# Gated LoRA MLP and LoRA linear in split float32: four of W_down's eleven chunks as one two-by-two block product with seven multiplications

### Which function is being tuned?

```python
# part 1: gated MLP with per-sequence LoRA, F = 1376, rank 16, scale 0.5
gate = x @ W_gate.T + 0.5 * (x @ A_gate[i].T) @ B_gate[i].T
up   = x @ W_up.T   + 0.5 * (x @ A_up[i].T)   @ B_up[i].T
act  = silu(gate) * up
x = x + act @ W_down.T + 0.5 * (act @ A_down[i].T) @ B_down[i].T
# part 2: linear with per-sequence LoRA, 512 -> 512, rank 32, scale 0.5
x = x + (x @ W.T + 0.5 * (x @ A[l]) @ B_w.T)
```

### What was edited?

The chunks 8, 6, 9 and 7 of W_down leave the ring. They form one two-by-two block product: the two output halves (tiles 0 and 1, tiles 2 and 3) by the two halves of the inner dimension (chunks 8 and 6, chunks 9 and 7), times the two token halves. It is computed with seven block products of 12 matmuls each (`down_product`), from four mixes of the activations (`act_mix_of`), four sums of weight blocks (`down_sum`), and four partial results that VectorE adds into x (`keep_in_x`). The other six full chunks stream through the ring for tiles 0 and 1 only; their columns for tiles 2 and 3 are loaded again later (`load_low`), each rounded into a place of its own, tile 2 (`low_step`) running after the seven products and tile 3 as before at the end. The loads for tiles 0 and 1 are issued ahead of B_down's. W of the last linear and x are loaded at other points, the last linear's blocks are rounded later, and its adapter product waits for `x1_ready` 5 instead of 3. The diff, cut:

```diff
-        order = [0] + list(range(2, FC))
+
+
+        firsts, seconds = (8, 6), (9, 7)
+        order = [0, 2, 3, 4, 5, FC - 1]
...
+        ring_hi, ring_lo = [[w[:, i * PAIR:(i + 1) * PAIR] for i in range(2)] for w in (w_hi, w_lo)]
+        PLACES = PAIR * 2 + TOK
+        down_at = {A11: PLACES, A12: PLACES + 3 * H, S1: PLACES + H, S2: PLACES + 2 * H, S3: 0, S4: PLACES, A22: PLACES + H}
+        down_order = [A11, A12, S1, S2, S3, S4, A22]
+        low_at = [PLACES + 2 * H, PLACES + 2 * H + P] + [i * P for i in range(len(order) - 2)]
+        low_hi, low_lo = [[w[:, at:at + P] for at in low_at] for w in (w_hi, w_lo)]
+        w_last_hi, w_last_lo = [w[:, PLACES + 2 * H + PAIR:].rearrange("p (i c) -> p i c", c=P) for w in (w_hi, w_lo)]
...
+            sp.wait_ge(down_lo_ready, len(order))
+            sp.dma_start(down_short_raw, w_down[1, 0:SHORT, :]).then_inc(down_short_arrived, 16)
+
+            sp.wait_ge(act_lo_ready, FC)
+            sp.wait_ge(act_mix_lo_ready, 4)
+            for k in range(HC):
+                sp.dma_start(x_full[k], x_t[k * P:(k + 1) * P, :]).then_inc(x_again[k], 16)
+            for k in range(2, HC):
+                load_one(k)
+            label = indices(1, LABELERS)
+            sp.wait_ge(b_down_ready, 1)
+            for b in range(SEQS):
+                sp.dma_start(a_one_raw[:, b * P:(b + 1) * P],
+                             a_one[bass.ds(label[b], 1), :, :].rearrange("i p n -> (i p) n")).then_inc(a_one_loaded, 16)
+            sp.dma_start(b_one_raw, b_one).then_inc(b_one_loaded, 16)
+            sp.wait_ge(b_one_ready, 1)
+            for i in range(2):
+                load_low(order[i], i)
+            sp.wait_ge(down_block_lo_ready, len(down_order))
+            for k in range(2):
+                load_one(k)
+            for i in range(2, len(order)):
+                sp.wait_ge(low_lo_ready, i - 1)
+                load_low(order[i], i % 2)
...
+        def down_banks(c):
+            return psum[:, bank_of(c):bank_of(c) + 2, :] if c < 2 else psum[:, c:c + 3:2, :]
...
+            act.wait_ge(down_p5_done, 1)
+            hi_of_block(A22)
+            hi_of_low(0)
+            hi_of_low(1)
+            act.wait_ge(down_u3_done, 1)
+            for i in range(2, 4):
+                hi_of_low(i)
+            act.wait_ge(down_p4_done, 1)
+            for k in range(2):
+                act.wait_ge(one_loaded[k], 16)
+            hi_of_one(A11)
+            for i in range(4, len(order)):
+                hi_of_low(i)
+            act.wait_ge(one_sum_ready, 2)
+            hi_of_one(S1)
+            act.wait_ge(low_step_done, len(order))
             act.wait_ge(one_sum_ready, 3)
             hi_of_one(S2)
             hi_of_one(S3)
...
             multiply_second(LAST, FC - 1)
+            lo_of_down(2, 0)
             lo_of_a_down(0)
             lo_of_a_down(1)
+            lo_of_block(A11)
+            lo_of_late_act(8)
+            lo_of_down(3, 1)
+            lo_of_late_act(9)
+            lo_of_late_act(10)
+            dve.wait_ge(act_lo_ready, FC)
+            act_mix_of(T1, act_mix[T3], act_mix[T1])
+            act_mix_of(T3, act_mix[T2], act_mix[T3])
+            lo_of_down(4, 0)
+            dve.wait_ge(act_mix_ready, 2)
+            act_mix_of(T2, act_mix[T2], act_mix[T1])
+            dve.wait_ge(act_mix_ready, 3)
+            act_mix_of(T4, act_mix[T4], act_mix[T2])
+            dve.wait_ge(down_pair_loaded[1], 32)
+            dve.wait_ge(down_block_lo_ready, 1)
+            down_sum(down_of[S3], down_of[A11], down_loaded_block(0, 1), ALU.subtract)
+            dve.wait_ge(down_sum_ready, 1)
+            down_sum(down_of[S1], down_loaded_block(0, 1), down_of[A22], ALU.add)
+            dve.wait_ge(up_left, FC - FIRST_W)
+            down_sum(down_of[S2], down_of[A22], down_of[S3], ALU.subtract)
+            dve.wait_ge(act_mix_ready, 4)
+            lo_of_act_mix(1, T1)
+            lo_of_down(5, 1)
+            lo_of_act_mix(2, T2)
+            lo_of_act_mix(3, T4)
+            lo_of_act_mix(4, T3)
+            lo_of_block(A12)
+            lo_of_block(S1)
+            dve.wait_ge(down_block_lo_ready, down_order.index(S1) + 1)
+            dve.wait_ge(down_sum_ready, 3)
+            down_sum(down_of[S4], down_of[A12], down_of[S2], ALU.subtract)
+            lo_of_block(S2)
+            dve.wait_ge(b_down_hi_ready, 1)
+            lo(down_short_lo[SHORT:P], b_down_raw, down_short_hi[SHORT:P], b_down_ready)
...
+            def keep_in_x(rows, banks, done, ready):
+                dve.wait_ge(done, 1)
+                nc.vector.tensor_tensor(mix_full(rows), banks, mix_full(rows), ALU.add).then_inc(ready, 1)
...
+            keep_in_x(T1, down_up_banks, down_p1_done, down_p1_kept)
             dve.wait_ge(t_down_left, 1)
             nc.vector.tensor_tensor(t_down[0], t_down[0], t_down[1], ALU.add).then_inc(t_down_ready, 1)
-            dve.wait_ge(down_hi_ready, 2 * FC - 1)
-            lo(down_short_lo[0:SHORT], down_short_loaded(), down_short_hi[0:SHORT], down_lo_ready)
+            lo_of_block(S3)
             dve.wait_ge(t_down_hi_ready, 1)
             lo(act_lo[1][SHORT:P], halves(t_down[0]), act_hi[1][SHORT:P], t_down_lo_ready)
-            for s in range(2):
-                dve.wait_ge(a_one_hi_ready, s + 1)
-                lo(a_one_hl[:, :, :, 1, s, :], a_one_loaded_columns(s), a_one_hl[:, :, :, 0, s, :], a_one_lo_ready)
+            lo_of_block(S4)
+            keep_in_x(T3, down_up_banks, down_u2_done, down_u2_kept)
+            dve.wait_ge(a_one_hi_ready, 1)
+            lo(a_one_hl[:, :, :, 1, 0, :], a_one_loaded_columns(0), a_one_hl[:, :, :, 0, 0, :], a_one_lo_ready)
+            dve.wait_ge(down_u2_kept, 1)
+            keep_in_x(T3, down_p5_banks, down_p5_done, down_p5_kept)
+            lo_of_block(A22)
+            keep_in_x(T2, down_up_banks, down_u3_done, down_u3_kept)
+            lo_of_low(0)
+            lo_of_low(1)
+            dve.wait_ge(a_one_hi_ready, 2)
+            lo(a_one_hl[:, :, :, 1, 1, :], a_one_loaded_columns(1), a_one_hl[:, :, :, 0, 1, :], a_one_lo_ready)
+            dve.wait_ge(down_short_hi_ready, 1)
+            lo(down_short_lo[0:SHORT], down_short_loaded(), down_short_hi[0:SHORT], down_short_lo_ready)
+            for i in range(2, 4):
+                lo_of_low(i)
+            lo_of_one(A11)
+            for i in range(4, len(order)):
+                lo_of_low(i)
+            for k in range(HC):
+                dve.wait_ge(one_loaded[k], 16)
+            dve.wait_ge(one_lo_ready, 1)
+            one_sum(one_of[S3], one_of[A11], one_loaded_block(0, 1), ALU.subtract)
+            dve.wait_ge(one_sum_ready, 1)
+            one_sum(one_of[S1], one_loaded_block(0, 1), one_of[A22], ALU.add)
+            dve.wait_ge(b_one_ready, 1)
+            one_sum(one_of[S2], one_of[A22], one_of[S3], ALU.subtract)
+            lo_of_one(S1)
+            dve.wait_ge(one_lo_ready, 2)
+            dve.wait_ge(one_sum_ready, 3)
+            one_sum(one_of[S4], one_of[A12], one_of[S2], ALU.subtract)
             lo_of_one(S2)
             lo_of_one(S3)
...
             lo_of_mix1(7, T3, 1)
-            lo_of_mix1(8, T4, 1)
             for j in range(2):
+                add_one(j, 1, one_up_bank(j), one_p6_done, j, one_p6_kept)
+                if j == 0:
+                    lo_of_mix1(8, T4, 1)
+                dve.wait_ge(one_p6_kept, j + 1)
                 add_one(j, 1, one_p5_bank(j), one_p5_done, j, one_p5_kept)
-            for j in range(2):
-                dve.wait_ge(one_p5_kept, j + 1)
-                add_one(j, 1, one_up_bank(j), one_p6_done, j, one_p6_kept)
                 dve.wait_ge(t_one_part_ready, j + 1)
...
-            a_down_after = {2: (0, 2), 3: (3, 4), 4: (5,), 5: (6,), 6: (7, 8), 7: (9, 10)}
-            for i in range(1, FC - 3):
+            a_down_after = {2: (8, 6), 3: (9, 7), 4: (0, 2), 5: (3, 4, 5, 10)}
...
+            def down_product(out, b, j, v_hi, v_lo, first=False, closes=True, closed=False):
+                pe.wait_ge(down_block_lo_ready, down_order.index(b) + 1)
+                for k in range(2):
+                    cols = slice(k * PAIR + j * P, k * PAIR + (j + 1) * P)
+                    w_h, w_l = [down_block(w, b)[:, cols] for w in (w_hi, w_lo)]
+                    for w, v in ((w_h, v_hi), (w_h, v_lo), (w_l, v_hi)):
+                        mm = nc.tensor.matmul(out, w, v[k], start=first and k == 0 and w is w_h and v is v_hi,
+                                              stop=closes and k == 1 and w is w_l, skip_group_check=closed)
+                return mm
...
+            pe.wait_ge(c12_ready, LAST)
+            for_pairs(down_up_bank, A11, of_act(act_hi, firsts, 0), of_act(act_lo, firsts, 0), first=True).then_inc(down_p1_done, 1)
+            for_pairs(lambda j: banks(j)[:, 0, :], A12, of_act(act_hi, seconds, 0), of_act(act_lo, seconds, 0), closes=False)
+            pe.wait_ge(act_mix_lo_ready, 4)
+            pe.wait_ge(down_p1_kept, 1)
```

(152 more changed lines are left out.)

122 lines of the change are left out of this document (79 added, 43 removed).

### What does the profiler show before the change?

How to read it: one execution, slowest core, us unless ns; L and a number is a source line. 1 busy time by engine, 2 the same in 40 slices (tenths; PEclk the granted TensorE clock), 3 DMA queues, 4 the chain that set the end, 5 groups by cost and what they waited for, 6 DMA issues and landing times.

```text
span 225.8 us, 3279 instructions
## 1 busy us (share of the span) xinstructions
PE 222.0 (98%) x1088; PEld 185.4 (82%) x1088; DVE 175.8 (78%) x264; ACT 116.2 (51%) x178; POOL 2.3 (1%) x6
## 2 busy tenths in 40 slices
PE   8999999999999999999999999999999999999995
PEld 3889988888788888887878888888888888889884
DVE  3789999899897989898897694316277999886873
ACT  4689798455464656656565564205232645362300
POOL 0000000000000000000000000000000300000000
DMA  6994250125423323241203303397520000000045
GB/s 230 364 259 130 67 158 12 52 71 153 122 61 112 82 83 71 100 105 41 94 3 99 123 9 104 124 314 287 162 63 0 0 0 3 0 1 0 0 180 194
DMA packets 15729, 22.78 MB, mean 101 GB/s; under 512 B 2530, under 2 KB 10114, under 8 KB 15714
## 3 DMA queue, kind: packets, MB, share of 16 engines
q1 hardware_dynamic: 15712, 22.59, 32.0%
q10 hardware_dynamic: 2, 0.00, 0.0%
HBM read 20.48 MB, written 2.10 MB: 100 GB/s over the span
## 4 chain that ended last, share of the span: by engine, by line
PE 98%; DVE 0%; issue 0%; POOL 0%; POOLq 0%
PE psum L1217 35%; PE psum L1166 29%; PE psum L1441 9%; PE psum L1206 5%; PE psum L1396 4%; PE psum L1319 4%; PE psum L1230 3%; PE psum L1417 3%; PE psum L1292 2%; PE psum L1176 2%; PE psum L1303 2%; PE psum L1185 1%; PE psum L1452 1%; DVE full L1157 0%; POOL warm L475 0%
## 5 line engine op out<-in xcount | busy, mean ns | idle before, releaser
L1217 PE MATMUL psum<-parts,w_hi 128*128 128x512 f32 x224 | 70.1, 394 | 0.0
L1217 PEld LDWEIGHTS psum<-parts,w_hi 128*128 128x128 f32 x224 | 40.0, 189 | 7.4 <-issue 0.2
L1217 PE MATMUL psum<-parts,w_lo 128*128 128x512 f32 x112 | 43.7, 390 | 0.0
L782 DVE TENSOR_TENSOR w_lo<-w_raw,w_hi 128x512 fp32r<-128x512 f32 (+4 forms) x42 | 21.0, 521 | 17.7 <-ACT w_hi L685 17.5
L1166 PE MATMUL psum<-parts,w_hi 128*128 128x512 f32 x128 | 34.3, 389 | 0.0
L1166 PEld LDWEIGHTS psum<-parts,w_hi 128*128 128x128 f32 x128 | 23.9, 188 | 4.9
L1217 PEld LDWEIGHTS psum<-parts,w_lo 128*128 128x128 f32 x112 | 21.0, 188 | 4.7
L782 DVE TENSOR_TENSOR parts<-full,parts 128x1024 fp32r<-128x1024 f32 (+1 forms) x21 | 21.0, 1017 | 4.1 <-ACT parts L558 2.8
L851 DVE TENSOR_TENSOR full<-psum,full 128x512 f32<-128x512 f32 x24 | 16.5, 687 | 6.0 <-ACT full L575 3.3
L1166 PE MATMUL psum<-parts,w_lo 128*128 128x512 f32 x64 | 19.7, 389 | 0.0
L1166 PE MATMUL psum<-early_act,w_hi 128*128 128x512 f32 x64 | 17.2, 391 | 0.0
(11 more groups left out here) (128 smaller groups left out, 355.7 us busy)
## 6 DMA issues: line engine op xcount, KB each, us to landing
w_raw<-w_gate_up SPq DMA_DIRECT2D x10, 512.0 KB, 3.8
b_raw<-b_gate_up SPq DMA_DIRECT2D x72, 48.0 KB, 2.0
full<-x_t SPq DMA_DIRECT2D x6, 512.0 KB, 7.2
w_raw<-w_down SPq DMA_DIRECT2D x11, 256.0 KB, 2.9
out_t<-full SPq DMA_DIRECT2D x7, 256.0 KB, 2.2
b_raw<-b_gate_up SPq DMA_DIRECT2D x8, 96.0 KB, 2.9
full<-first SPq DMA_DIRECT2D x1, 640.0 KB, 5.0
sums<-a_gate_up SPq DMA_DIRECT2D x8, 64.0 KB, 4.7
```

The lines of the kernel that those rows point to most:

```text
L782: nc.vector.tensor_tensor(out, raw, hi.bitcast(F32), ALU.subtract).then_inc(ready, 1)
L1217: mm = nc.tensor.matmul(out, w, v[k], start=first and k == 0 and w is w_h and v is v_hi, stop=closes and k == 1 and w is w_l, skip_group_c ...
```

### What were the times without the change?

| what | value |
|---|---|
| time, median of 3 runs | 227.35 us (227.04 to 227.49) |
| the profiled execution: its own time, its span | 227.54 us, 225.8 us |
| TensorE matmul (PE) busy | 222.0 us, 98% of the span, 1088 matmuls |
| TensorE weight load (PEld) busy | 185.4 us, 82% |
| VectorE (DVE) busy | 175.8 us, 78% |
| ScalarE (ACT) busy | 116.2 us, 51% |
| mean DMA rate | 101 GB/s |

### What happened to the run time?

The kernel now needs 0.95% more time.

The changed kernel takes 229.91 us (median of 7 runs, 228.37 to 230.34). Against the kernel before, timed beside it (227.49 us, 227.04 to 228.38), the ratio is 1.0095 (95% interval 1.0064 to 1.0126): 0.95% slower, though it has twelve matmuls fewer. The profiled execution took 229.91 us, with a span of 228.1 us against 225.8.

A forecast was written before the change was run, and what follows sets the result against it. The prediction took TensorE to bound the kernel wherever the change acts. Its terms, -2.7 + 0.2 + 2.1 + 0.1 = -0.3 us, gave 227.0 us, range 225.4 to 228.7.

The forecast's parts named there:

- The saving: W_down stage on TensorE's path: 84 matmuls of 512 columns instead of 96, 12 fewer, -2.7 us.
- Small waits in the stage: Up to the last block product: small waits for the fifth and sixth ring chunks or the eighth activation, +0.2 us.
- VectorE's lateness: Ahead of the last linear's adapter product: x ready at 203.0 us, while the product could start at 200.9, +2.1 us.
- What a wait costs: At the last linear's adapter product: TensorE's wait counted as +2.1 us, with nothing for slower matmuls behind it.
- The sums behind it: Behind the last linear's adapter product: the kept sums may add a little, +0.1 us.
- The strongest way to slower: Last stage: VectorE's delay not absorbed, adapter sum gates third block product; mid-kernel ring wait about 1 us: 228.4 us.

### Why was the prediction wrong: the clock behind the wait, and the order of two sums?

The forecast was 227.0 us, within 225.4 to 228.7 us; the changed kernel took 229.91 us.

- **The saving: right.** The prediction took 12 matmuls of 512 columns off TensorE's path, 2.7 us. The W_down stage became 2.14 us shorter (70.32 to 68.18 us), and the kernel that had both faults mended, with the block product kept, was 0.94% faster than the kernel before (225.35 against 227.59 us median).
- **Small waits in the stage: right in place, too small.** It allowed 0.2 us. There was one, 0.25 us of idle time ahead of the sixth ring step. From start to start, the eight matmuls ahead of it and the four behind it take 0.53 us longer than the same elsewhere in the stage (2.22 and 1.03 us instead of 1.81 and 0.91), nearly all of the 0.6 us between 2.14 and 2.72.
- **VectorE's lateness: right.** It said that ScalarE's cast of blocks S2 and S3 of the last linear would wait for tile 2's last step, that VectorE's run of additions and roundings would end at 201.0 and both halves of tile 3 be ready at 203.0. The trace has 201.10 and 203.10 (202.42 plus 0.68), and the adapter product starts at 203.16 instead of 200.9. This is a stretch 2.27 us longer; predicted 2.1.
- **What a wait costs: the step that failed.** The sum took TensorE's wait ahead of the adapter product of the last linear at its own length, 2.1 us, and put nothing for the work behind it. The granted clock fell to 0.50 within half a microsecond of the wait's end (0.50 from 203.6 us on, the wait ends at 203.16), and the adapter product took 5.43 us from start to end instead of 3.84: +1.6 us. That the wait did it was shown from three sides: with the wait filled by 12 repeated matmuls the clock stayed at 1.00 and the product at 3.83 us; with the wait removed by another order it did too; and in the kernel before, made late by one more wait of ScalarE (and with its adapter product waiting for all of x, as after the change), the clock fell in the same place (wait 2.30 us, granted clock 0.50 from 206.6 to 209.8 us, product 5.43 us, 231.14 us in all).
- **The sums behind it: mis-sized.** The prediction gave "the kept sums" 0.1 us. The change had put VectorE's second sum of the S2 product, a block product of the last linear, behind a low part, a sum of S1 and a piece of the adapter values, though TensorE waits for it. In every profiled kernel with this order, late or not, the 36 matmuls of the S2, S3 and S4 products took 9.24 to 9.30 us, with 0.69 us of idle time among them; with the old order they took 8.19 us, no idle time. That is +1.05 us in the changed kernel.
- **The strongest way to slower, 228.4 us, had part of it:** it saw the adapter sum stand in the way of a block product in the last stage, and in the chain of the changed kernel a piece of the adapter values does stand (212.10 to 212.79 us) ahead of the sum for which the S3 product waits. But that came from the order of the sums and not from VectorE's delay, since it stayed when the delay was gone; its 1 us for a ring wait was 0.5 us; and it too left out the clock, so the time came out above the range.

Term by term, from the forecast of -0.3 us to the 2.34 us by which the last matmul ended later: +1.59 us for the clock, +0.95 for the sums, +0.36 for the W_down stage, +0.17 for the wait, and -0.43 for an earlier start.

The main cause of the measured outcome: the change gave TensorE back 2.1 us, and an order of work on ScalarE and VectorE took 3.9 us (a start 2.3 us later and 1.6 us lost at a granted clock of 0.50 behind it). VectorE stood idle for 5.01 us behind a cast that was bound, by a shared place in memory, to a step of TensorE. With only that cast and its low parts moved behind the additions of x, all work kept, the kernel took 226.87 us instead of 229.91. The other 1 us went to the order of the sums. The start of the stage came 0.43 us earlier in the profiled run; matmuls near the start of the kernel were 0.45 us earlier already (7.95 against 8.40 us), in code that is the same.

The extra work of VectorE, 17.6 us, wasn't the cause: it lies mostly between 140 and 160 us, where VectorE was busy for 6.55 us before and for 19.14 us after, and what TensorE lost there is the wait of 0.25 us, 0.53 us from start to start. With all of VectorE's work kept and only the order changed, the 2.1 us wait was gone.

### What carries over to other kernels?

Price a wait of TensorE at its length, and ask also for slow work behind it: here 2.1 us of idle time cost 3.9 us (a start 2.27 us later, and 1.59 us more for the matmuls behind it, at a granted clock of 0.50 from 203.6 to 206.8 us), while behind 0.69 us of idle time the granted clock was 1.00. When work is taken off the bounding engine, all deadlines behind it move up; follow the engine that feeds it in its own order, look for idle time that ends on the bounding engine itself, and see whether what stands in the queue behind can go first. And where a result releases TensorE, let nothing that TensorE doesn't wait for stand ahead of it.

### What did the runs show of the hardware?

- In the profiled execution of the changed kernel the granted clock was 1.00 in every stretch of 5 us up to 200 us; behind one idle time of TensorE of 2.10 us, which ended at 203.16 us, it was 0.50 from 203.6 to 206.8 us. In the profiled execution of the kernel before with late casts it was 1.00 in every stretch of 5 us up to 205 us, and behind an idle time of 2.30 us, which ended at 206.42 us, it was 0.50 from 206.6 to 209.8 us. Of the executions without a profile only the mean clock is known: with the profiled one, six of the seven of the changed kernel have 0.991 to 0.993 and one has 1.000, and three of the four of the other have 0.992 or 0.993 and one has 0.999. Where the clock was lower in them, and behind what, isn't shown.
- Behind the idle times of 0.25 us (ending at 146.83 us) and 0.69 us (ending at 213.55 us) in the changed kernel the granted clock was 1.00 (from 146 to 151 and from 212 to 220 us).
- With the idle time of 0.69 us among them, the 36 matmuls of the S2, S3 and S4 products took 1.05 us longer (9.24 instead of 8.19 us) at a granted clock of 1.00. The matmuls of 512 columns ahead of the adapter product start 0.23 us apart, but each is recorded as 0.39 us long, so the idle time is counted only from the end of the last record: 2.10 us of it (201.06 to 203.16) are 2.49 us between two starts, 2.26 more than usual there.
- With 12 additional matmuls in the gap the stretch from the start of the last linear to the end of the adapter product took 12.02 instead of 13.16 us. The medians, 229.28 and 229.91 us, point the same way, with overlapping intervals.
